# State-space mixer and expert layer: block 0's router sums in a free PSUM bank, carry powers later, low weight parts moved to the second walk, opening tile by halves, idle products in prologue and scan

### What is the reference?

```python
# x: [2, 2048, 256]; state 64; 8 experts with 1024 hidden units
u = x_n @ W_in + b_in
gate = sigmoid(x_n @ W_gate + b_gate)
h = h @ A + u_t @ Bm                       # scan over time
y = (hs @ C.T + u @ D.T) * gate
x1 = x + y @ W_out + b_out
e = argmax(softmax(ln(x1) @ router_w.T))   # one expert for each token
out = x1 + square(relu(ln(x1) @ expert_fc[e])) @ expert_proj[e].T
```

### What was edited?

Block 0's router sums are turned into another bank than those of the later blocks, and ahead of the eighth powers. The carry powers go from blocks 2 to 7 to blocks 4 to 9 and from bank 2 to bank 7, and the waits of the input product on their copies go; the chunk weights are made in blocks 2 and 3, and the router mean in block 10. GpSimd still rounds the first expert's high parts in the first walk, but subtracts for the low parts in blocks 2 to 9 of the second, half a piece at a time. The first square root goes ahead of the second power's copies, and the first low part ahead of two statistics. The opening tile is fetched, normalized, turned and split by halves of 128 rows. Idle products are added in the prologue (4 and 2) and one in each of the scan's four rounds; ahead of the opening tile 22 and 6 become 18, 3 and 3.

```diff
--- before.py
+++ after.py
@@ -245,6 +245,11 @@
         s_idc = sem("s_idc")
         s_odc = sem("s_odc")
         s_in = sem("s_in")
+        s_in0 = sem("s_in0")
+        s_xe0 = sem("s_xe0")
+        s_xet0 = sem("s_xet0")
+        s_xeh0 = sem("s_xeh0")
+        s_xel0 = sem("s_xel0")
         s_xe = sem("s_xe")
         s_kept = sem("s_kept")
         s_xet = sem("s_xet")
@@ -291,8 +296,14 @@
         PIECES = 4
         PIECE = WC // PIECES
 
+        def sums_of(i):
+            return bank[5] if i else bank67[:, 0, :]
+
         YCAT = bank67[:, 1, 0:D]
         YROUTE = bank67[:, 1, D:D + (KC + 1) * NE]
+
+        def half_x(h):
+            return bank[4 - h][:, :].rearrange("p (k h c) -> p k h c", h=2, c=P)[:, :, h, :]
 
         def wait_apart(engine, *waits):
 
@@ -369,9 +380,6 @@
                 c = slice(k * PIECE, (k + 1) * PIECE)
                 pool.wait_ge(s_rawf if k < PIECES // 2 else s_rawp, 16)
                 pool.tensor_scalar(wh[0][:, c], wraw[:, c], 1.0, 0.0, ALU.mult, ALU.add).then_inc(s_wsh, 1)
-                pool.wait_ge(s_wsh, k + 1)
-                pool.tensor_tensor(wl[0][:, c], wraw[:, c], wh[0][:, c].bitcast(F32),
-                                   ALU.subtract).then_inc(s_wsl, 1)
 
             def low_weights(par, nth, k):
 
@@ -389,7 +397,7 @@
                         last = pool.tensor_tensor(row, row, b_out_s[:], ALU.add)
                     last.then_inc(s_bias, 1)
                 first_weights(k)
-                if k == 1:
+                if k == 2:
                     pool.wait_ge(s_rm, 1)
                     pool.tensor_tensor(router_c[:], w_mix_s[:, :, 0:NE],
                                        router_mean[:].unsqueeze(1).to_broadcast([P, KC, NE]),
@@ -416,7 +424,14 @@
 
             low_y(0, 0, False)
             low_y(1, 1, False)
-            with pool.Fori(1, L // 2) as q:
+            pool.wait_ge(s_wsh, PIECES)
+            for q in range(1, 1 + PIECES):
+                for par in range(2):
+                    low_y(q * 2 + par, par, True)
+                    c = slice((q - 1) * PIECE + par * PIECE // 2, (q - 1) * PIECE + (par + 1) * PIECE // 2)
+                    last = pool.tensor_tensor(wl[0][:, c], wraw[:, c], wh[0][:, c].bitcast(F32), ALU.subtract)
+                last.then_inc(s_wsl, 1)
+            with pool.Fori(1 + PIECES, L // 2) as q:
                 for par in range(2):
                     low_y(q * 2 + par, par, True)
 
@@ -452,9 +467,9 @@
                                             result[:, h, :], None, bounds_check=NTOK - 1, oob_is_err=False) \
                         .then_inc(s_out, 16)
 
-            for h in range(2):
+            for h, done in ((0, s_in0), (1, s_in)):
                 pool.indirect_dma_start(fetched[:, h, :], None, scratch[:, :],
-                                        bass.IndirectOffsetOnAxis(ap=ids[:, h:h + 1], axis=0)).then_inc(s_in, 16)
+                                        bass.IndirectOffsetOnAxis(ap=ids[:, h:h + 1], axis=0)).then_inc(done, 16)
             pool.sem_inc(s_idc, 1)
             pool.wait_ge(s_kept, 1)
             pool.wait_ge(s_xe, 1)
@@ -496,7 +511,7 @@
             run_expert(0, NE - 2)
             first, end = expert_tiles(NE - 1)
             run_tiles(first, end)
-            pool.wait_ge(s_in, end * 32 + 64)
+            pool.wait_ge(s_in, end * 32 + 48)
             pool.wait_ge(s_out, end * 32 + 32)
 
 
@@ -530,28 +545,28 @@
                 copies(n + 1, pairs)
 
             powers_of(0, 1)
+            std1(0)
             powers_of(1, 2)
-            std1(0)
             powers_of(2, 4)
 
             def chunk_half(n):
 
                 both = bank67[S:2 * S, n, :].rearrange("p (k two s) -> p k two s", two=2, s=S)
-                copies(5 + 6 * n, [(chunk_w[(1 - m) * S:(2 - m) * S, n * 4:(n + 1) * 4, :], both[:, :, m, :])
+                copies(5 + n, [(chunk_w[(1 - m) * S:(2 - m) * S, n * 4:(n + 1) * 4, :], both[:, :, m, :])
                                for m in range(2)])
 
             def carry_powers(n):
 
                 r = n // 2
                 if n % 2 == 0:
-                    copies(6 + n, [(carry_w[:, 3 * r + 1, :], bank[2][0:S, 0:S]),
-                                   (carry_t[:, 2 * r, :], bank[2][0:S, 2 * S:3 * S])])
+                    copies(7 + n, [(carry_w[:, 3 * r + 1, :], bank67[0:S, 1, 0:S]),
+                                   (carry_t[:, 2 * r, :], bank67[0:S, 1, 2 * S:3 * S])])
                 else:
                     pairs = [(carry_w[:, 3 * r + 2:3 * r + 4, :].rearrange("p k s -> p (k s)"),
-                              bank[2][0:S, 0:2 * S])]
+                              bank67[0:S, 1, 0:2 * S])]
                     if r < 2:
-                        pairs.append((carry_t[:, 2 * r + 1, :], bank[2][0:S, 2 * S:3 * S]))
-                    copies(6 + n + n // 5, pairs)
+                        pairs.append((carry_t[:, 2 * r + 1, :], bank67[0:S, 1, 2 * S:3 * S]))
+                    copies(7 + n, pairs)
 
             def high1(i, par, free):
                 act.wait_ge(s_xt, i + 1)
@@ -590,7 +605,7 @@
             def router_a(i):
                 act.wait_ge(s_e, i + 1)
                 act.copy(rows[:, :, bass.ds(i, 1), D:D + NE].rearrange("p b o e -> p b (o e)"),
-                         bank[5][:, 0:NB * NE].rearrange("p (b e) -> p b e", e=NE)).then_inc(s_rx, 1)
+                         sums_of(i)[:, 0:NB * NE].rearrange("p (b e) -> p b e", e=NE)).then_inc(s_rx, 1)
 
             def block_a(i, par, free, more=True, kind=ACT.Sigmoid):
                 gate_a(i, par, free)
@@ -604,28 +619,27 @@
             gate_a(0, 0, False)
             high1(1, 1, False)
             std1(1)
+            router_a(0)
             powers_of(3, 8)
+            high1(2, 0, True)
+            gate_a(1, 1, False)
             sigmoid_a(0, 0, ACT.Identity)
-            gate_a(1, 1, False)
-            high1(2, 0, True)
             sigmoid_a(1, 1, ACT.Identity)
-            router_a(0)
             router_a(1)
             std1(2)
-            for i in range(2, 8):
+            for i in range(2, L - 3):
                 block_a(i, i % 2, True, kind=ACT.Identity if i < LATE else ACT.Sigmoid)
-                if i == 2:
-                    chunk_half(0)
-                carry_powers(i - 2)
-                if i == 6:
-                    chunk_half(1)
+                if i < 4:
+                    chunk_half(i - 2)
+                if 4 <= i < 10:
+                    carry_powers(i - 4)
                 if i == 5:
                     std1(3)
-            act.wait_ge(s_yc, 1)
-            act.activation(router_mean[:], YROUTE[:, 0:NE], ACT.Copy, scale=1.0 / D).then_inc(s_rm, 1)
-            for i in range(8, L - 3):
-                block_a(i, i % 2, True)
-                late_sigmoid(i - 8)
+                if i >= 8:
+                    late_sigmoid(i - 8)
+                if i == 10:
+                    act.wait_ge(s_yc, 1)
+                    act.activation(router_mean[:], YROUTE[:, 0:NE], ACT.Copy, scale=1.0 / D).then_inc(s_rm, 1)
             block_a(L - 3, 1, True)
             late_sigmoid(LATE - 1)
             act.wait_ge(s_yc, 2)
@@ -685,7 +699,7 @@
 
             def keep(t):
 
-                act.wait_ge(s_in, t * 32 + 32)
+                act.wait_ge(s_in, t * 32 + 16)
                 act.copy(kept[:, bass.ds(t % 2, 1), :, :].rearrange("p o h d -> p (o h) d"),
                          fetched[:, :, 0:D]).then_inc(s_kept, 1)
 
@@ -743,8 +757,14 @@
                     run_tiles(first + 1, end)
 
             act.wait_ge(s_ids, 1)
+            def high_half(h, turned, done):
+                act.wait_ge(turned, 1)
+                act.copy(xe_h[:, :, h * P:(h + 1) * P], half_x(h)).then_inc(done, 1)
+
+            high_half(0, s_xet0, s_xeh0)
+            high_half(1, s_xet, s_xeh)
+            act.wait_ge(s_in0, 16)
             keep(0)
-            high_x(0)
             with act.Fori(0, NE // 2 - 1) as q:
                 for par in range(2):
                     run_expert(par, q * 2 + par)
@@ -765,6 +785,12 @@
                 return pe.matmul(dst, lhs, rhs, start=True, stop=True)
 
 
+            def keep_busy(count):
+                for _ in range(count):
+                    one(bank[4][:, 0:P], ones[:], ident[:])
+
+            pe.wait_ge(s_const, 3)
+            keep_busy(4)
             pe.wait_ge(s_ab, 32)
 
             def powers_of(n, m):
@@ -788,16 +814,15 @@
                 r = n // 2
                 tr = pow_t[:, 3, :] if r == 0 else carry_t[:, 2 * r - 1, :]
                 t2 = carry_t[:, 2 * r, :]
-                if n:
-                    pe.wait_ge(s_pcp, 5 + n)
+                pe.wait_ge(s_pcp, 6 + n)
                 if n % 2 == 0:
-                    one(bank[2][0:S, 0:S], tr, carry_w[:, 3 * r, :])
-                    last = one(bank[2][0:S, 2 * S:3 * S], carry_w[:, 3 * r, :], tr)
+                    one(bank67[0:S, 1, 0:S], tr, carry_w[:, 3 * r, :])
```

(57 more changed lines are left out.)

### What does the profiler show before the change?

One profiled execution on the slowest core, in us unless ns is written; L12 is line 12 of the kernel. 1 busy time (PEld: TensorE's weight loads), 2 busy tenths in 40 slices (PEclk: granted clock), 3 DMA queues, 4 the chain that ended last, 5 costly groups with the idle time before them and its releaser, 6 DMA issues.

```text
span 410.2 us, 8881 instructions
## 1 busy us (share of the span) xinstructions
PE 389.4 (95%) x2909; PEld 356.3 (87%) x2909; DVE 265.9 (65%) x552; ACT 221.9 (54%) x441; POOL 230.3 (56%) x240
## 2 busy tenths in 40 slices
PE   3898999999998899999999999999999999999994
PEld 2677888757777658999999999999999999999994
DVE  4979674427778882565666765665676566567662
ACT  2555777324343251857645957645755764575542
POOL 5076586324335153396873587863684676368444
PEclk9999999989999998999999999999999999999998
DMA  7940000000211731135261044251152135100221
GB/s 236 358 175 1 2 2 1 2 0 2 107 79 46 261 139 28 27 129 170 42 238 50 21 140 157 82 202 52 35 199 98 29 89 196 52 21 26 60 53 40
DMA packets 13766, 37.38 MB, mean 91 GB/s; under 512 B 2604, under 2 KB 8111, under 8 KB 11696
## 3 DMA queue, kind: packets, MB, share of 16 engines
q1 hardware_dynamic: 9312, 26.81, 18.3%
q0 software_dynamic: 4064, 10.20, 8.9%
q10 hardware_dynamic: 368, 0.08, 0.1%
HBM read 28.53 MB, written 9.60 MB: 93 GB/s over the span
## 4 chain that ended last, share of the span: by engine, by line
PE 86%; DVE 7%; issue 2%; ACT 2%; POOL 1%; DMA 1%; DVEq 0%; ACTq 0%; POOLq 0%
PE bank L760 24%; PE bank L761 23%; PE bank L762 23%; PE bank L765 10%; PE bank L1000 2%; PE bank L807 2%; DVE xn L1077 1%; PE bank L910 1%; DMA ab_t_s<-ab_t_dram 1%; DVE hu L1092 1%; PE bank L991 1%; POOL xt_l L414 1%; DVE wh L1274 1%; PE bank L849 1%; PE bank L840 1%
## 5 line engine op out<-in xcount | busy, mean ns | idle before, releaser
L760 PE MATMUL bank<-wh,hid_l 128*128 128x256 f32 x320 | 92.3, 288 | 0.0
L760 PE MATMUL bank<-xe_h,wl 128*128 128x256 f32 x320 | 90.8, 284 | 0.0
L761 PE MATMUL bank<-xe_l,wh 128*128 128x256 f32 x320 | 90.7, 284 | 0.0
L762 PE MATMUL bank<-xe_h,wh 128*128 128x256 f32 x320 | 90.7, 284 | 0.0
L762 PE MATMUL bank<-wh,hid_h 128*128 128x256 f32 x320 | 90.7, 283 | 0.0
L761 PE MATMUL bank<-wl,hid_h 128*128 128x256 f32 x320 | 90.6, 283 | 0.0
L707 ACT ACTIVATE gate<-bank 128x512 f32<-128x512 f32 x80 | 47.6, 595 | 69.7 <-PE bank L762 69.7
L1300 DVE SCALAR_TENSOR_TENSOR bank<-bank,gate 128x512 f32<-128x512 f32 x80 | 55.9, 699 | 34.5 <-ACT gate L707 34.2
L380 POOL TENSOR_TENSOR wl<-wraw,wh 128x1024 fp32r<-128x1024 f32 x28 | 67.0, 2420 | 1.5 <-ACT wh L699 1.3
L760 PEld LDWEIGHTS bank<-xe_h,wl 128*128 128x128 f32 x320 | 61.5, 192 | 0.4 <-DVE xe_l L1293 0.4
L762 PEld LDWEIGHTS bank<-xe_h,wh 128*128 128x128 f32 x320 | 61.5, 192 | 0.0
(11 more groups left out here) (182 smaller groups left out, 729.3 us busy)
## 6 DMA issues: line engine op xcount, KB each, us to landing
wraw<-fc_dram SPq DMA_DIRECT2D x8, 1024.0 KB, 4.8
wraw<-proj_dram SPq DMA_DIRECT2D x8, 1024.0 KB, 5.0
x_rows<-rows SPq DMA_DIRECT2D x4, 1064.0 KB, 4.1
rows<-x_in_dram SPq DMA_DIRECT2D x6, 512.0 KB, 8.7
rows<-x_in_dram SPq DMA_DIRECT2D x4, 256.0 KB, 4.0
fetched<-x_rows,id_in POOLq DMA_INDIRECT x42, 2.9
out_dram<-gate,id_out POOLq DMA_INDIRECT x40
place_s<-place_dram SPq DMA_DIRECT2D x1, 264.0 KB, 4.9
```

Of the source, the lines that this page charges most:

```text
L760: pe.matmul(dst, lhs[1], rhs[0], start=start, stop=False)
L761: pe.matmul(dst, lhs[0], rhs[1], start=False, stop=False)
L762: return pe.matmul(dst, lhs[0], rhs[0], start=False, stop=stop)
```

### What were the times without the change?

| what | value |
|---|---|
| median of 3 runs | 410.18 us (410.11 to 410.36) |
| profiled execution | 411.93 us, span 410.2 us |
| mean granted TensorE clock | 0.987 |
| TensorE busy | 389.4 us (95%) |
| VectorE / ScalarE / GpSimd busy | 265.9 / 221.9 / 230.3 us |
| chain that ended last | PE 86%, DVE 7%, issue 2%, ACT 2% |

### Faster or slower?

Faster: a run takes 1.1% less time than it did.

| kernel | median | lowest to highest | ratio to before |
|---|---|---|---|
| before | 410.34 us (6 runs) | 410.11 to 410.79 | |
| changed | 405.60 us (6 runs) | 405.06 to 407.90 | 0.9894 (0.9873 to 0.9915) |

The change takes 4.7 us. The two traced executions are further apart, 410.2 and 404.2 us of span, because the one of before ran through more stretches at the lower TensorE clock.

What follows compares the result with a forecast made beforehand. The prediction took TensorE as last to be ready at all four places changed, with short waits. Its terms, 2.5 + 1.0 + 1.0 + 0.5 = 5.0 us of gain, gave 405.2 us, between 403.2 and 407.6.

Steps and rivals of the forecast that it cites:

- First walk: First walk over the blocks: 2.5 of 3.7 us TensorE idle time come back; the rest is full of products and stays.
- first-named cause: First walk: VectorE's copies and norms stretch while GpSimd subtracts the low parts, one copy taking 2.32 us; no separate size.
- Second walk: Second walk: bound by TensorE, with room on GpSimd for half a piece in each block; no gain counted.
- Scan: Scan and the 10 us around it: idle products hold the clock, granted 0.87 before; 1.3 us possible, 1.0 us counted.
- Opening tile: Ahead of the opening tile: idle products ran past the rows being ready; four fewer and halved copies give 1.0 us.
- Prologue: Prologue: an earlier first square root and a busier TensorE may give 0.5 us, an estimate.
- The way to a slower kernel: Second walk and scan: halved subtractions cost 0.7 us in each of eight blocks, idle products delay the scan; 411.2 us, slower 0.02.

### Why the prediction of the total held, and which of its steps did not

The forecast was 405.2 us (403.2 to 407.6); the kernel took 405.6 us, 4.7 us less than before. That the total held so closely is luck: by the traces the first walk gave 2.2 us more than its term, and the scan, put down as a gain of 1.0 us, cost 0.95 us.

**Main cause.** The first walk over the blocks is shorter. What shortens it most is that block 0's router sums have a bank of their own, and that the carry powers come later, in a bank that no block product waits for; the chunk weights and the router mean changed place with them. This part alone took the kernel before from 410.05 to 407.43 us (ratio 0.9928, 0.9901 to 0.9955), and putting it back into the changed kernel cost 3.0 us (408.57 us), some 2.4 us of it against the one run of the changed kernel whose granted clock was as low. Named in the traces are a wait of 1.1 us of TensorE until ScalarE had emptied the sums' bank, and one of 0.3 us for ScalarE's carry copies; both are in every trace without this part and in none with it. How the rest divides among the bank, the moved chunk weights and the moved powers was not tried apart.

**First walk, put at 2.5 us: too small.** The step took the idle time that TensorE's windows showed, 3.7 us, as the ceiling, and the rest of the walk as full. From block 0's copy to block 15's the walk went from 58.8 to 54.1 us in the two traces, 4.7 us. Windows of the walk up to block 5's copy and from there on, before and then changed: stretch, length, busy PE, PEld, DVE, ACT, POOL, granted clock, DMA.

```profile
16.61:39.36 22.75, 20.12 (x148) 16.64 (x147) 20.42 (x66) 14.92 (x46) 13.33 (x17) 1.00 0.38 142
39.36:75.37 36.01, 34.95 (x263) 30.57 (x263) 22.35 (x38) 26.16 (x67) 24.04 (x27) 1.00 0.00 1
```

```profile
15.88:35.14 19.26, 18.83 (x134) 15.37 (x133) 18.69 (x65) 13.74 (x39) 11.10 (x16) 1.00 0.49 180
35.14:69.94 34.80, 34.69 (x273) 31.27 (x273) 16.96 (x38) 26.48 (x72) 16.76 (x24) 1.00 0.01 2
```

The idle time fell from 2.6 to 0.4 us in the first stretch and from 1.1 to 0.1 us in the second, 3.2 us in all: more than the 2.5 us that the step took. The other 1.5 us lay in time that the profile calls busy, since matmul records overlap and their ends are modelled, so that short gaps between them do not show.

**Its first-named cause, GpSimd's subtractions, was real; in the times it came second.** In a kernel that still has them in the walk, a 64x256 copy of VectorE that takes 0.29 us alone took 1.85 us inside a subtraction of 2.39 us, and ended 0.15 us behind it. The Trainium skill, in "SBUF — State Buffer", section "SBUF: two separate sides", says that VectorE and GpSimd share a pair of ports that one instruction holds until it ends while the other waits; the trace agrees, 1.85 us against 0.29 us. TensorE's waits for VectorE's norms in the walk, 2.1 us before, were gone when only the subtractions were moved, and the walk was 2.5 us shorter in that trace; with the subtractions put back into the changed kernel they were 1.5 us instead of 0.4 us, and the walk was 1.6 us longer. In the medians this gave 0.5 us (0.9976, 0.9953 to 0.9999) and cost 1.0 us. Of the ten runs with the subtractions moved alone, the two with a granted clock of 0.997 took 407.3 and 407.8 us, and the other eight 409.3 to 410.8 us, where the kernel before took 409.7 to 410.7 us with the clock at 0.997 or 0.998. What became of the gain in the other eight is not shown.

**Second walk: GpSimd has room, right.** It took 49.84 us with the subtractions and 49.88 us without.

**Scan, put at 1.0 us of gain: wrong sign.** The step read the granted clock of 0.87 behind the scan and held that idle products would keep it up. The scan became 0.95 us longer (5.22 to 6.17 us), since each product stands in TensorE's queue between two rounds. The six passes behind it took 1.69 us at the fast level and 2.95 us at the slow one, and which of the two came did not follow the products: with them the slow level came in one trace of five (granted clock 0.89, passes 2.93 us), without them in two of four, and the changed kernel without them had clock 1.00 and passes of 1.69 us. Without the products it took 405.04 us, 0.6 us less. Nine traces can't exclude that they make the slow level rarer; in the medians they do not pay for themselves.

**Opening tile, put at 1.0 us: the blocking is there only when the clock has fallen, and the size was smaller.** The step said that 22 idle products blocked TensorE after the rows were ready, and took 0.31 us for each. That is a mean over both levels: in the trace before, seven of their 21 distances are 0.42 to 0.43 us and most others 0.23. Where the clock stayed up, 22 of them took 5.36 us, 0.24 us each, and ended 0.4 us before the rows were ready. With the tile whole again the kernel took 406.04 us, 0.4 us more, with overlapping intervals. From the ids to the tile's first product the halves gave 0.3 to 0.6 us where the clock stayed up (7.04 to 7.20 us against 7.53 to 7.66) and 0.7 us where it fell (7.82 to 7.84 against 8.55 to 8.57). What they give is in part the split itself: the last copy and the last subtraction work on 256 columns, 0.37 and 0.42 us, where they worked on 512 (0.59 and 0.69 us).

**Prologue, put at 0.5 us: direction right, size open.** Without its six idle products the kernel took 405.90 us, 0.3 us more and within the interval. The earlier square root started 2.5 us behind the first statistics before and 1.9 us behind them after (7.45 and 4.92 us in the timeline, where the chain enters it at 7.55, then 7.07 and 5.21 us). Neither it nor the first low part ahead of two statistics was tried alone, and what they give of the 4.7 us is open.

**The way to a slower kernel** (0.7 us lost in each of eight blocks of the second walk) did not come. Its smaller half, idle products in the way of the scan, did, with 0.95 us.

### What carries over to other kernels?

When a stage is called full because TensorE's busy share is 96%, look at the distance between blocks as well: small handovers between engines, such as a result bank to be emptied or a copy of a side product to be made before the next block's product, can hide in the busy share (1.5 of 4.7 us here), and a free bank and a later place for the side products were together worth 2.6 us. Put fillers against a low clock only where the engine waits anyway, measure the stage with and without them in several traces, and don't size a step by a mean over both clock levels. A trace is one run: the low parts alone gained 4.6 us of span between two traces and 0.5 us between two medians. A median hides something too, so sort the runs by their granted clock before comparing them: with these low parts moved, 407.3 and 407.8 us at 0.997, and 409.3 us or more below.

### What did the runs show of the hardware?

The granted clock behind the scan and ahead of the opening tile has two outcomes. In nine traces the stage behind the scan, whose instructions are the same in all, takes 4.45 to 4.46 us (six times) or 5.69 to 5.86 us (three times), and the stage from the ids to the tile 7.04 to 7.66 us (five times) or 7.82 to 8.57 us (four times), always the longer one where the granted clock falls to 0.66 to 0.75 in a window of 5 us there. In the prologue the records show a clock of 1.00 throughout, while the first block's products come every 0.21 us for some time and then every 0.12 us: of the 16 distances behind the first one, 8, 8, 9 and all 16 are at the slow distance in the four traces without idle products ahead of them, and 0, 0, 0, 3 and 12 in the five with them. The Trainium skill, in "TensorE: Matmul & The Clock Gate", section "What's actually happening", says that the number of products at the low clock at a kernel's start differs from run to run; the traces agree, if the slow distances are that clock: none in three, 3 in one and 12 in another of five kernels whose prologue has the same products.
